# Part of a graph network's second dense layer as float16 parts, on Trainium2

**Profiler page.** How to read it: one execution, slowest core, us unless ns; L and a number is a source line. 1 busy time by engine, 2 the same in 40 slices (tenths; PEclk the granted TensorE clock), 3 DMA queues, 4 the chain that set the end, 5 groups by cost and what they waited for, 6 DMA issues and landing times.

```text
span 414.6 us, 9810 instructions
## 1 busy us (share of the span) xinstructions
PE 403.3 (97%) x3834; PEld 301.0 (73%) x3834; DVE 314.3 (76%) x810; ACT 212.1 (51%) x421; POOL 161.6 (39%) x163
## 2 busy tenths in 40 slices
PE   8999999999999999999999999999999999899991
PEld 5555549999458999964899998468999954344671
DVE  6986888999587577786767588597668767478984
ACT  5544645533875331269533033982322276897385
POOL 1007845462743622155364123544522261000474
PEclk9999999999999999999999999999999999999997
DMA  5420000003063000302600003090000005700067
GB/s 188 101 55 2 1 0 3 2 2 103 0 135 72 2 2 2 103 3 76 126 0 0 0 0 101 0 187 18 2 2 2 2 2 207 299 0 2 2 187 220
DMA packets 35921, 22.91 MB, mean 55 GB/s; under 512 B 17311, under 2 KB 34350, under 8 KB 34862
## 3 DMA queue, kind: packets, MB, share of 16 engines
q1 hardware_dynamic: 35460, 22.23, 19.4%
q10 hardware_dynamic: 426, 0.20, 0.2%
HBM read 9.84 MB, written 8.39 MB: 44 GB/s over the span
## 4 chain that ended last, share of the span: by engine, by line
PE 94%; DVE 2%; ACT 2%; POOL 0%; issue 0%; ACTq 0%
PE banks L1445 23%; PE banks L1447 22%; PE banks L1446 22%; PE banks L1810 7%; PE banks L1861 5%; PE banks L1815 3%; PE banks L1875 2%; PE banks L1848 2%; ACT feats L871 1%; PE banks L1457 1%; PE banks L1867 1%; DVE stats L1332 1%; PE banks L1493 1%; PE banks L1888 0%; PE banks L1558 0%
## 5 line engine op out<-in xcount | busy, mean ns | idle before, releaser
L1445 PE MATMUL banks<-coef,feats 128*128 128x128 f16 x576 | 97.1, 220 | 0.0
L1447 PE MATMUL banks<-coef,feats 128*128 128x128 f16 x576 | 97.1, 220 | 0.0
L1446 PE MATMUL banks<-coef,feats 128*128 128x128 f16 x576 | 97.1, 220 | 0.0
L592 POOL TENSOR_TENSOR s_x<-s,s_x 128x512 f16<-128x512 f32 x24 | 31.2, 1300 | 73.4 <-ACT s_x L779 50.3
L1445 PEld LDWEIGHTS banks<-coef,feats 128*128 128x128 f16 x576 | 56.3, 98 | 0.2
L1446 PEld LDWEIGHTS banks<-coef,feats 128*128 128x128 f16 x576 | 56.3, 98 | 0.1
L1447 PEld LDWEIGHTS banks<-coef,feats 128*128 128x128 f16 x576 | 56.3, 98 | 0.0
L1156 DVE SCALAR_TENSOR_TENSOR s<-banks,s 128x512 f32<-128x512 f32 x64 | 42.1, 686 | 7.6 <-PE banks L1447 6.2
L812 ACT ACTIVATE s<-s,shift,rstd 128x128 f32<-128x128 f32 x64 | 27.8, 482 | 38.7 <-POOL shift L563 38.6
L610 POOL TENSOR_TENSOR feats<-x_all,feats 128x512 f16<-128x512 f32 x24 | 27.5, 1157 | 30.8 <-ACT feats L765 30.2
L779 ACT ACTIVATE s_x<-s 128x512 f16<-128x512 f32 x24 | 15.0, 625 | 43.7 <-DVE s L1156 37.7
(11 more groups left out here) (278 smaller groups left out, 1079.8 us busy)
## 6 DMA issues: line engine op xcount, KB each, us to landing
s<-in_x SPq DMA_DIRECT2D x16, 256.0 KB, 3.5
x_kept<-s_x SPq DMA_DIRECT2D x4, 1024.0 KB, 4.5
x_all<-x_kept SPq DMA_DIRECT2D x4, 1024.0 KB, 7.9
out<-feats SPq DMA_DIRECT2D x15, 256.0 KB, 2.8
z_all<-in_adj SPq DMA_DIRECT2D x4, 256.0 KB, 3.5
z_all<-in_L_gnn_W SPq DMA_DIRECT2D x2, 128.0 KB, 3.6
out<-feats ACTq DMA_DIRECT2D x1, 128.0 KB, 3.3
out<-feats SPq DMA_DIRECT2D x1, 128.0 KB, 3.7
```

The source lines that it names most:

```text
L592: pool.tensor_tensor(split_block(q, 1), blocks[q], split_block(q, 0), ALU.subtract).then_inc(b_lo, 1)
L1445: pe.matmul(dst, sta[0], mov[0], start=first, stop=False)
L1446: pe.matmul(dst, sta[0], mov[1], start=False, stop=False)
L1447: return pe.matmul(dst, sta[1], mov[0], start=False, stop=last)
```

**Starting point.**

| | us |
|---|---|
| timed, median of 3 (lowest to highest) | 425.44 (424.44 to 425.66) |
| the profiled execution, its own time | 416.39 |
| its span | 414.6 |
| TensorE busy | 403.3 (97%) |
| VectorE busy | 314.3 (76%) |
| ScalarE busy | 212.1 (51%) |
| GpSimd busy | 161.6 (39%) |

**Task.**

```python
x = layernorm(x + L0(x))     # eight Euler steps on a graph, float32
x = layernorm(x + L1(x))
# L1, on features of 16 x 512 nodes x 128:
agg = einsum('nm,bmd->bnd', A_hat, features)
h   = relu(batchnorm(agg.reshape(-1, 128) @ W1.T + b1, g1, be1))   # 256 hidden columns
out = batchnorm(h @ W2.T + b2, g2, be2)     # the layer that changes: float32 256 -> 128
```

**Change tried.** Pairs 3, 5 and 7 of the second layer are multiplied as float16 parts: `W2` is split by GpSimd into a high and a low part, y likewise, and three products for each half (high by high, low by high, high by low) replace one in float32. For half 0 of such a pair GpSimd applies scale and bias in place (`cut_first`), VectorE takes the maximum with zero; for half 1 ScalarE does the whole relu. VectorE then rounds to the high part (`part_high`) and GpSimd subtracts it for the low part (`part_low`). ScalarE's last copy of Z moves behind its relus of the first half of pairs 0 and 1, and TensorE waits for it only before the fifth tile. The loops over groups 1 and 2 are written out on every engine.

```diff
@@ -330,6 +330,11 @@
             return feats[:, 1 + p, 2 * i:2 * i + 2, h, j * (N // 2):(j + 1) * (N // 2)]
 
         y_full = s01[:, :, :, :].rearrange("p k t c -> p (k t c)").rearrange("p (q h n) -> p q h n", q=2, h=HT)
+        y_split = m_pow[:, 0:2].rearrange("p q h t m -> p q (h t m)").rearrange("p q (h k n) -> p q h k n", h=HT, k=2)
+        w2s = m_pow[:, 2].rearrange("p h t m -> p (h t m)")[:, 0:2 * HT * D].rearrange("p (k h d) -> p k h d", k=2, h=HT)
 
         y_fin = feats[:, 0:2].rearrange("p i b h n -> p (i b h n)").bitcast(F32).rearrange(
             "p (q j b c) -> p q j b c", q=PLACES, j=2, b=GB)
@@ -403,6 +408,13 @@
         bn_rstd = sem("bn_rstd")
         affine_ready = sem("affine_ready")
         y_full_ready = sem("y_full_ready")
+        w2_hi = sem("w2_hi")
+        w2_lo = sem("w2_lo")
+        y_scaled = sem("y_scaled")
+        y_cut0 = sem("y_cut0")
+        y_cut1 = sem("y_cut1")
+        y_part_hi = sem("y_part_hi")
+        y_part_lo = sem("y_part_lo")
         o_hi = sem("o_hi")
         o_saved = sem("o_saved")
         fin_stats = sem("fin_stats")
@@ -500,6 +512,14 @@
         EPS_OUT = EPS * (G_SCALE * X_SCALE) ** 2
         FIN_DONE = {p: max(n for n, step in enumerate(FIN_STEPS) if step[0] == p) + 1 for p in range(PAIRS)}
 
+        SPLIT_PAIRS = (3, 5, 7)
+        WHOLE_PAIRS = tuple(p for p in range(PAIRS) if p not in SPLIT_PAIRS)
+        def cut(p, h):
+            return z_all[:, h, p * 2 * N:(p + 1) * 2 * N]
         def out_place(n, b):
 
 
@@ -634,14 +654,39 @@
 
             group(0, True)
             x_sums(1)
-            with pool.Fori(1, G - 1) as g:
+            for g in range(1, G - 1):
                 group(g, False)
                 x_sums(g + 1)
             group(G - 1, False)
 
+            pool.tensor_copy(w2s[:, 0], w2t[:, :, :]).then_inc(w2_hi, 1)
+            pool.wait_ge(w2_hi, 1)
+            pool.tensor_tensor(w2s[:, 1], w2t[:, :, :], w2s[:, 0], ALU.subtract).then_inc(w2_lo, 1)
             for h in range(HT):
                 pool.wait_ge(bn_var, h + 1)
                 pool.tensor_tensor(bnw[:, 1, h:h + 1], bnw[:, 0, h:h + 1], half[:, 0:1], ALU.pow).then_inc(bn_rstd, 1)
+            def cut_first(k, p):
+                pool.tensor_scalar(cut(p, 0), cut(p, 0), bnw[:, 4, 0:1], bnw[:, 5, 0:1], ALU.mult,
+                                   ALU.add).then_inc(y_scaled, 1)
+            def part_low(k, p, h):
+                pool.wait_ge(y_part_hi, HT * k + h + 1)
+                pool.tensor_tensor(y_split[:, k % 2, h, 1], cut(p, h), y_split[:, k % 2, h, 0],
+                                   ALU.subtract).then_inc(y_part_lo, 1)
+            pool.wait_ge(affine_ready, 1)
+            pool.wait_ge(act_read, ACT_SETUP + G * ACT_PER)
+            cut_first(0, SPLIT_PAIRS[0])
+            for k, p in enumerate(SPLIT_PAIRS):
+                part_low(k, p, 0)
+                if k + 1 < len(SPLIT_PAIRS):
+                    cut_first(k + 1, SPLIT_PAIRS[k + 1])
+                part_low(k, p, 1)
             pool.wait_ge(bn_var, HT + 1)
             pool.tensor_tensor(bnw[:, 1, 0:1], bnw[:, 0, 0:1], half[:, 0:1], ALU.pow).then_inc(bn_rstd, 1)
             for n, (p, (a, e)) in enumerate(FIN_STEPS):
@@ -819,7 +864,8 @@
                         act.wait_ge(x_loaded, g * (16 * GB) + 32 * GB)
                         x_high()
                     hi_of(f"agg{b}", agg[:, b, 0, :], 1.0 / L_SCALE)
-                for n, (b, h, k) in enumerate(Z_LAST if last else Z_TURNS):
+                for n, (b, h, k) in enumerate(Z_LAST[:-1] if last else Z_TURNS):
                     act.wait_ge(bank_read if last else matmuls_done, u0 + (G_READ if last else G_NTH)["z0"] + n)
                     act.activation(z_all[:, h, bass.ds(g * (GB * N) + b * N, N)], banks[:, k, :],
                                    ACT.Copy).then_inc(act_read, 1)
@@ -828,19 +874,20 @@
                 carry_act(2)
 
             group(0, True, False)
-            with act.Fori(1, G - 1) as g:
+            for g in range(1, G - 1):
                 group(g, False, False)
             group(G - 1, False, True)
 
 
             def relu(p, h, a, e):
-                return act.activation(y_full[:, p % 2, h, a:e], z_all[:, h, p * 2 * N + a:p * 2 * N + e], ACT.Relu,
+                return act.activation(y_full[:, WHOLE_PAIRS.index(p) % 2, h, a:e], z_all[:, h, p * 2 * N + a:p * 2 * N + e], ACT.Relu,
                                       scale=bnw[:, 4, h:h + 1], bias=bnw[:, 5, h:h + 1])
 
             def hidden(p):
 
-                if p >= 2:
-                    act.wait_ge(matmuls_done, U_OUT + 2 * (p - 2) + 2)
+                i = WHOLE_PAIRS.index(p)
+                if i >= 2:
+                    act.wait_ge(matmuls_done, U_OUT + 2 * WHOLE_PAIRS[i - 2] + 2)
                 for h in range(HT):
                     relu(p, h, 0, 2 * N).then_inc(y_full_ready, 2)
 
@@ -849,7 +896,7 @@
                 act.wait_ge(bank_read, U_OUT + 2 * p + 2)
                 act.activation(o_split[:, p, 0, :], out_banks(p), ACT.Copy, scale=X_SCALE / Z_SCALE).then_inc(o_hi, 1)
 
-            act.wait_ge(act_read, ACT_SETUP + G * ACT_PER)
+            act.wait_ge(act_read, ACT_SETUP + G * ACT_PER - 1)
             act.wait_ge(affine_ready, 1)
 
             for h in range(HT):
@@ -857,9 +904,18 @@
                 for b in range(2):
                     relu(0, h, b * N, (b + 1) * N).then_inc(y_full_ready, 1)
                 relu(1, h, 0, 2 * N).then_inc(y_full_ready, 2)
-            for p in range(2, PAIRS):
+                if h == 0:
+                    act.wait_ge(bank_read, U_OUT)
+                    b_last, h_last, k_last = Z_LAST[-1]
+                    act.activation(z_all[:, h_last, ((G - 1) * GB + b_last) * N:((G - 1) * GB + b_last + 1) * N],
+                                   banks[:, k_last, :], ACT.Copy).then_inc(act_read, 1)
+            act.wait_ge(act_read, ACT_SETUP + G * ACT_PER)
+            for p in range(2, PAIRS, 2):
                 hidden(p)
+                act.activation(cut(p + 1, 1), cut(p + 1, 1), ACT.Relu, scale=bnw[:, 4, 1:2],
+                               bias=bnw[:, 5, 1:2]).then_inc(y_cut1, 1)
                 out_high(p - 2)
+                out_high(p - 1)
             out_high(PAIRS - 2)
             out_high(PAIRS - 1)
 
@@ -1354,7 +1410,7 @@
                 affine_of(1, 2)
 
             group(0, True, False)
-            with dve.Fori(1, G - 1) as g:
+            for g in range(1, G - 1):
                 group(g, False, False)
             group(G - 1, False, True)
 
@@ -1370,11 +1426,26 @@
 
             dve.tensor_scalar(centred[:], ident[:], -1.0 / D, None, ALU.add)
             dve.memset(shift_rows, 0.0)
+            def part_high(k, h):
+                p = SPLIT_PAIRS[k]
+                if k >= 2:
+                    dve.wait_ge(matmuls_done, U_OUT + 2 * SPLIT_PAIRS[k - 2] + 2)
+                if h == 0:
+                    dve.wait_ge(y_scaled, k + 1)
+                    dve.tensor_scalar(cut(p, 0), cut(p, 0), 0.0, None, ALU.max).then_inc(y_cut0, 1)
+                dve.wait_ge((y_cut0, y_cut1)[h], k + 1)
+                dve.tensor_copy(y_split[:, k % 2, h, 0], cut(p, h)).then_inc(y_part_hi, 1)
+            part_high(0, 0)
             for n in range(2):
                 out_stats(n)
             for p in range(1, PAIRS - 1):
                 for n in (2 * p, 2 * p + 1):
                     out_stats(n)
+                if p < 2 * len(SPLIT_PAIRS):
+                    part_high(p // HT, p % HT)
                 out_low(p - 1)
                 if 2 * p + 2 == EARLY:
                     dve.wait_ge(bank_read, U_OUT + EARLY)
@@ -1824,7 +1895,7 @@
                             parts(lambda h: agg[:, b, h, :]), True, True).then_inc(matmuls_done, 1)
 
             group(0, True, False)
-            with pe.Fori(1, G - 1) as g:
+            for g in range(1, G - 1):
                 group(g, False, False)
             group(G - 1, False, True)
 
@@ -1838,7 +1909,6 @@
                     pe.matmul(banks[:, NB - 1, :], ident16[:], ahat[:, 0, 0, :], start=True, stop=True)
 
             keep_warm(9)
-            pe.wait_ge(act_read, ACT_SETUP + G * ACT_PER)
 
 
             for h in range(HT):
@@ -1850,16 +1920,29 @@
                     if h == HT - 1:
                         mm.then_inc(matmuls_done, 1)
 
+            pe.wait_ge(act_read, ACT_SETUP + G * ACT_PER)
             for n in range(4, B):
                 p = n // 2
                 if n % 2 == 0 and p >= PLACES:
 
                     pe.wait_ge(o_saved, p - PLACES + 1)
+                if p in SPLIT_PAIRS:
+                    q = SPLIT_PAIRS.index(p)
+                    pe.wait_ge(w2_lo, 1)
+                    for i, (part, h, k) in enumerate(((0, 0, 0), (0, 0, 1), (0, 1, 0), (0, 1, 1), (1, 0, 0), (1, 1, 0))):
+                        if n % 2 == 0 and k == 0:
+                            pe.wait_ge(y_part_lo if part else y_part_hi, q * HT + h + 1)
```

(10 more changed lines are left out.)

**Predicted.** TensorE bounded the second layer before; VectorE and GpSimd would become the pace: 5 to 6 us of new work, less 4 us idle time and 0.4 us, plus about 1 us delay, about 2 us later: 427.5 us, 423.3 to 432.0.

**After the run.** The edit hardly moved the run time (+0.31%).

The changed kernel takes 417.43 us (median; 417.12 to 417.92). The kernel before has two levels, about 416.1 and 424 to 426 us, and its median falls on one or the other by how many runs took the long way: 425.44 us ahead of the prediction, 424.47 us beside the changed kernel, whose runs have one level only. The comparison sets the changed kernel against the runs of before at the lower level: ratio 1.0031, 95% interval 1.0020 to 1.0042, so at like levels it is slower by 0.3%, some 1.3 us; by the medians of all runs it is 7 to 8 us faster. Both profiled executions are of that lower level, spans 414.6 and 415.4 us.

What follows compares the result with a forecast made beforehand.

Steps and rivals of the forecast that it cites:

- the loops cost nothing that the chain shows, so their removal counts as zero: Loops over groups 1 and 2: writing them out was counted as 0 us because the chain showed no cost.
- the prediction's sum of 2 us: Whole kernel: new work less VectorE's idle time and TensorE's earlier start, plus a first-pass delay, about 2 us later.
- TensorE's saving of 2.7 us: Second layer, six tiles: six float16 products (1.29 us) replace two float32 ones (1.735 us), 0.445 us less each.
- VectorE and GpSimd as the pace: Second layer: nine added VectorE passes (5.4 to 10.8 us) and GpSimd's 6 to 7 us per two pairs outlast TensorE's 6.05 us.
- Hold-ups between GpSimd and VectorE: Second layer's added VectorE passes: they can be held up, perhaps by GpSimd, as L981 took 927 ns instead of 222.
- The sum of the layer: Second layer: VectorE and GpSimd become the pace, giving about 2 us later in all.
- the moved Z copy: Start of the second layer: last Z copy behind the first relus lets TensorE start perhaps 0.4 us earlier.
- 5 to 6 us of new work less 4 us of idle time: VectorE in the second layer: some 5 to 6 us of added work, partly absorbed by 4 us of its idle time.
- the delay at VectorE's first pass: VectorE ahead of the second layer's first statistics: a delay of about 1 us at the first pass.

**Why the prediction was wrong about the time and right about VectorE.**

The prediction was 427.5 us, 423.3 to 432.0; the changed kernel took 417.43 us. The change did two things to the time, and the prediction saw one. At like levels it made the kernel slower by 0.3% (ratio 1.0031, 1.0020 to 1.0042), because the second layer now waits for VectorE: with the split alone taken out of the changed kernel it took 415.8 instead of 417.43 us. And with TensorE's loop over groups 1 and 2 it took away a stall, seen at the loop's jump back in the one long execution that was traced; 28 of 42 runs of the kernel before were some 8.5 us longer than the others. That is why the median fell from 425.44 to 417.43 us.

- **The step that failed: "the loops cost nothing that the chain shows, so their removal counts as zero", with 425.44 us as the start of the sum.** The median was 425.44 us, the profiled execution 416.39 us: the trace was not one of the executions that the median stood for, and what made them 9 us longer could not be in it. The prediction took the mechanism from one level and the time from the other. With the loops alone written out, the kernel before took 415.8 to 416.25 us in four runs; with only TensorE's loop written out, 415.8 to 416.6 us in ten runs; with only TensorE's loop kept, 425 us in two runs of four; with all loops put back in the changed kernel, 425.5 to 426.4 us in five of six. A trace of one of these shows TensorE idle for 6.61 us between two iterations, with no releaser that the profile names, and then at half clock for 2 us. From the lower level, 416.1 us, the prediction's sum of 2 us would have given 418.1, against 417.43.
- **TensorE's saving of 2.7 us: the price was right, and it was all lost to waits.** A float16 product took 0.215 us as forecast. But TensorE's products ran from 353.39 to 381.41 us, 28.0 us, as long as before (354.26 to 382.24). Of the gain 1.9 us went into waits for GpSimd's low parts, 1.6 us of it in one wait. The rest went the same way: counted from start to start, at 0.215 us for a product, those three hold-ups took 2.4 us (the wait as listed begins only where the product before has run out), and the float32 products of the third pair, ahead of the first split one, took 3.67 us instead of 3.47. VectorE's roundings came late, so GpSimd started late (it idled 7.0 us for them), so TensorE waited.
- **VectorE and GpSimd as the pace: right for VectorE, wrong for GpSimd.** Nine passes, eight at about 0.69 us and one at 1.38 us, came to 6.9 us; 0.6 to 1.2 us each had been estimated. VectorE went from 16.58 to 19.30 us busy in the same 20.82 us, its work ran one behind the other from 363.5 us to the end of the last statistics, and that end moved from 383.00 to 384.02 us. Leaving the three maxima out made the kernel 1.4 us faster, to 416.0 us, with the instructions of the other engines unchanged. GpSimd's work for two pairs, 6 to 7 us by the prediction, was 5.5 us (twice 2.13 and 1.20), and it stood idle for 7.0 us waiting for VectorE's roundings.
- **Hold-ups between GpSimd and VectorE: right in kind, small in size.** One maximum (1.38 us) began at 372.42 us, while GpSimd's subtraction ran from 371.12 to 373.25 us, and ended 0.55 us after it; a scaling of GpSimd's beside a rounding took 1.72 instead of 1.20 us. The lines of VectorE, then of GpSimd, in the changed kernel (start us, us, what):

```profile
369.49 0.68 DVE L1439 CAST m_pow<-z_all 128x1024 f16<-128x1024 f32 x1
...
372.42 1.38 DVE L1437 TENSOR_SCALAR z_all<-z_all 128x1024 f32<-128x1024 f32 x1
```

```profile
369.43 1.72 POOL L672 TENSOR_SCALAR z_all<-z_all,bnw 128x1024 f32<-128x1024 f32 x1
371.12 2.13 POOL L678 TENSOR_TENSOR m_pow<-z_all,m_pow 128x1024 f16<-128x1024 f32 x1
```

  These are the only two places where such a pass and GpSimd's work overlap; the other passes ran while GpSimd was idle, in 0.68 to 0.69 us. With the maxima left out, the same 1.38 us fell on the rounding in that place. The Trainium skill, "SBUF — State Buffer", section "Who interferes with whom", says that a VectorE instruction in a mode that uses both ports and a GpSimd instruction lock each other out for a whole instruction. The trace agrees in part: at both overlaps one of the two took longer, the maximum by 0.69 us and the scaling by 0.52 us. The maximum had begun after GpSimd's work, but the scaling's record begins 0.06 us ahead of the rounding's, so the rows don't show that it was always the later one that waited, nor in which mode VectorE ran.
- **The sum of the layer: +2 us forecast, +1.3 us measured.** The split cost 1.6 us (417.43 against 415.8 us without it); the moved Z copy won 0.46 us in the chain (3.08 instead of 3.54 us from the scale's first step to the first product), where 0.4 us had been forecast; in the time that is 0.2 us (415.8 against 416.0 us), less than the runs' scatter. From the first statistics to the last the layer grew by 1.5 us (from 24.1 to 25.6), as the forecast 5 to 6 us of new work less 4 us of idle time would have it. The term that was sized too high is the delay at VectorE's first pass: 1 us forecast, but the first statistics started at 358.41 us, 0.47 us earlier than before (358.88), behind a TensorE that had started 0.87 us earlier, so the delay was 0.4 us.

What stays open: why the jump of TensorE's loop costs 6.6 us in some executions and nothing that can be seen in others. The profile's instruction queue tells them apart. In the long execution it moved nine blocks of code between 190 and 270 us, the first two of them, 0.03 MB, during the standstill; in the two short executions of kernels with TensorE's loop that were traced it moved none in that stretch. The code is TensorE's: over the whole span the queue moved 24 blocks in those two, and 30 in each of the five traces with TensorE's loop written out, whether the other engines had loops or not. So in the long execution the loop's code was brought in again from the jump on. That TensorE waited for it is likely but not shown: the second block began at 200.8 us, and TensorE went on at 203.68 us. Why only some executions bring it in again is not known. In the long one a 1 MB store and a transposing load ran beside it, but the same transfers run in the executions without the stall, and moving them wasn't tried. The Trainium skill, "Runtime: NRT & Kernel Launch", section "Instruction fetch mechanics", says that a taken branch to code outside the fetched window forces a fetch of the target before the engine goes on. The long execution agrees with it, by the place of the 6.61 us and by the two blocks of code in it.

**What to carry to other kernels.**

Compare the profiled execution's own time with the median before any sum: where they differ by more than the runs' scatter (416.39 against 425.44 us here), the trace doesn't hold what the median is made of, and a loop on the engine that sets the end is worth writing out as a test. Work taken from the engine that bounds a stage is only worth what the next engine has free: here VectorE had about 4 us of idle time in the stage and was given 5.5 us of passes there (6.9 with the two ahead of its first statistics), and TensorE's 2.7 us came back as waits. Two iterations of a loop, and so one jump back, were enough for the stall.

**What the runs showed of the hardware that was not expected.**

TensorE stood still for 6.61 us at a loop's jump in the long execution that was traced. Of the runs with that loop 35 of 52 were at the upper level, and none of 38 runs without it; the loops of the three other engines cost nothing that the times show (415.8 to 416.6 us). The jump itself is free in a short execution: the first product of the second iteration followed the last of the first after 0.21 us, and no code was brought in for the second iteration (no block between 190 and 270 us), where the long execution brought in nine. After the stall the granted clock was 0.50 (1.2 GHz) for 2 us and 0.87 for 2 us more, so the stall cost about 1.4 us beyond its own length.
